# Summing squares of three token groups on VectorE and ScalarE instead of TensorE, with part of the rounding moved to GpSimd

## The chip, the cores and the metric

One core of a Trainium2 chip runs the whole program. The metric is device time in microseconds (us). Engines are named PE or TensorE (matmuls), DVE or VectorE, ACT or ScalarE, POOL or GpSimd, and SP (the engine that issues most DMAs).

## The reference

2048 tokens (4 x 512) of 1024 features go through two post-norm layers. All tensors are float32.

```
attn = einsum('ds,td->st', w1, w2) * sparse_mask
x = layernorm(x + gelu(einsum('bds,st->bdt', x, attn) + b2))
w = dequantised weight: a 4-bit code per entry, looked up in a table per output row
    (an 8-bit table is used for tokens whose norm is over 64)
x = layernorm(x + einsum('bsi,oi->bso', x, w) + bias)
layernorm(x) = (x - mean(x)) / sqrt(var(x) + 1e-5)
```

Below, z is x + gelu(...), the input of the first layernorm. Its variance needs, for each token, the sum of z and the sum of z squared over 1024 features.

## The kernel before

Features lie on the 128 partitions, in KB = 8 blocks; tokens lie along the free axis in GROUPS = 4 groups of 512, or TILES = 16 tiles of 128. Each float32 operand of a large matmul is split in a rounded part (hi) and the remainder (lo), and three products are summed: hi x hi, hi x lo, lo x hi.

The program runs in five stages; a list of instructions per engine is written by hand, and each engine goes through its list in order, waiting on semaphores.

1. To about 44 us: loads, and the masked product of w1 and w2 (L430).
2. To about 93 us: the mixing matmuls and gelu of the four groups (`own`, `beside`, `excess`; gelu at L706). `add_x` on GpSimd issues the DMAs that add x to gelu's output (L1377).
3. From 93 to 155 us: the first quarter of the output columns. For each tile j TensorE does `early_part(0, j)`: 24 matmuls (L559 to L561) of 256 columns or so. One tile ahead of it goes `tile_squares(j + 1)`: 8 matmuls (L542) of hi with hi and lo side by side, whose diagonals hold the sums of squares. VectorE reads them with `read_squares` (L1097) into `zsq`. In the same loop ScalarE rounds z (`make_z_hi`, L767) and VectorE makes the remainder (`make_z_lo`, L1034) by the list `FIRST_Z`; and both decode the weights, block by block, in `DECODE` = 11 steps each: ScalarE makes leaves (L724), VectorE merges them with copy_predicated (L992) and makes bit planes (L977). `FIRST_STEPS` and `SECOND_STEPS` say how many steps stand beside each tile. ScalarE also saves each part (`save`, L817). Decoded blocks are transposed on TensorE by `turn(b)` (L498), which waits for `add_identity` (L1004) of its block. GpSimd makes mean and 1/sqrt(var) of each tile (`tile_statistics1`, L1329 to L1344) and, after the last, finds tokens of high norm (`find_high`, L1361 to L1371, with a power of 16 columns at L1367).
4. From 155 to about 216 us: the second quarter of the columns and, for tiles 0 to 3, the third, with the rest of the decode.
5. From 216 us: the last stage. Four tiles of 24 matmuls of 256 columns, then eleven of 24 matmuls of 512 columns, and the last tile in two halves. TensorE has four banks for the tiles: tile j waits for `biased`, the second `add_bias` of tile j - 4.

In the last stage the four slower engines form a loop around each tile j:

```
VectorE: add_bias(j, 1)                 (L1112, waits for the tile's matmuls)
GpSimd:  mean_of_tile2(j)               (L1349, L1351, wait for add_bias)
ScalarE: square2(j)                     (L827, waits for the mean)
GpSimd:  rstd_of_tile2(j)               (L1356, L1358, wait for the square)
VectorE: normalise2(j)                  (L1117, waits for rstd)
```

VectorE's list for one tile is `add_bias(j, 0)`, `normalise2(j - 1)`, `add_bias(j, 1)`, so a second half of tile j + 1 stands behind the normalisation of tile j. GpSimd's list is `rstd_of_tile2(j - 1)`, `mean_of_tile2(j)`. The last tile has its own end (`last_part`, L1156; `normalise_last`, L1168).

## Time and profile before

| | us |
|---|---|
| median of 3 runs | 307.38 |
| the three runs | 307.62, 307.38, 307.0 |
| span of the profiled execution, first to last instruction | 303.5 |
| TensorE busy | 289.2 (95%) |
| VectorE busy | 196.6 (65%) |
| ScalarE busy | 183.9 (61%) |
| GpSimd busy | 107.2 (35%) |

The profile gives the profiled execution by its span alone; its own time stands among the three runs without being marked. The median lies 3.9 us above the span: what lies before the first and after the last instruction. Busy time is the union of an engine's instructions. Since matmuls are pipelined, the duration of one matmul is longer than the pace at which they follow each other.

### The profile page before, as it was taken

Reading aid. Unit: us, or ns where it says so; the run is one execution under the profiler, and the core shown is the slowest. Engines: PE = TensorE matmul, PEld = TensorE weight load, DVE = VectorE, ACT = ScalarE, POOL = GpSimd, SP = SyncE. Lnnn points to the kernel's source line nnn. Section 1 sums busy time; section 2 is a strip of 40 time slices with the busy share of each in tenths; the row PEclk is TensorE's granted clock in tenths of the full one; section 3 lists DMA queues with packets and bytes.
Section 4 is the critical chain, followed back from the end, with each engine's and each line's share of the span. In section 5 each row is a group of like instructions: output and inputs, shape, how many; then the busy total and the mean of one; then the engine's idle time right before and its main releaser. Section 6 shows DMA issues by size and latency. Waiting matters only on the chain.

```text
span 303.5 us, 5064 instructions
## 1 busy us (share of the span) xinstructions
PE 289.2 (95%) x1907; PEld 253.9 (84%) x1907; DVE 196.6 (65%) x351; ACT 183.9 (61%) x244; POOL 107.2 (35%) x179
## 2 busy tenths in 40 slices
PE   7899998999999999999999999999999999999990
PEld 3788766666769999999999999999998888788780
DVE  2669998997868978898776785504135345344362
ACT  1965458988998967976986979341144453312210
POOL 4000002343344977798788200000033333323321
PEclk9999999999999999999999999999999999999996
DMA  6999999999999301111101111119237875444223
GB/s 222 398 355 356 377 383 294 247 260 227 207 193 200 87 21 37 35 37 35 37 35 38 52 45 44 54 36 257 91 129 250 265 253 199 172 153 158 104 101 118
DMA packets 28480, 49.78 MB, mean 164 GB/s; under 512 B 2464, under 2 KB 11936, under 8 KB 28448
## 3 DMA queue, kind: packets, MB, share of 16 engines
q1 hardware_dynamic: 23536, 40.79, 38.9%
q0 software_dynamic: 4352, 8.39, 15.4%
q8 instruction: 17, 0.28, 0.4%
q10 hardware_dynamic: 560, 0.20, 0.3%
q14 instruction: 15, 0.12, 0.1%
HBM read 36.79 MB, written 12.58 MB: 163 GB/s over the span
## 4 chain that ended last, share of the span: by engine, by line
PE 78%; SPq 7%; DVE 5%; DMA 3%; ACT 2%; issue 2%; POOL 1%; POOLq 0%; DVEq 0%
PE acc L559 20%; PE acc L561 19%; PE acc L560 19%; PE acc L542 5%; PE acc L488 4%; DMA w<-in_w2d 3%; PE acc L463 2%; SPq L273 2%; PE acc L498 2%; PE acc L465 2%; PE acc L464 2%; SPq L272 1%; SPq L277 1%; PE acc L430 1%; PE acc L475 1%
## 5 line engine op out<-in xcount | busy, mean ns | idle before, releaser
L559 PE MATMUL acc<-lin,zz 128*128 128x256 f32 (+2 forms) x424 | 130.3, 307 | 0.3 <-issue 0.3
L561 PE MATMUL acc<-lin,zz 128*128 128x256 f32 (+2 forms) x424 | 129.9, 306 | 0.0
L560 PE MATMUL acc<-lin,zz 128*128 128x256 f32 (+2 forms) x424 | 129.7, 306 | 0.0
L559 PEld LDWEIGHTS acc<-lin,zz 128*128 128x128 f32 x424 | 80.1, 189 | 4.6 <-issue 0.5
L560 PEld LDWEIGHTS acc<-lin,zz 128*128 128x128 f32 x424 | 80.3, 189 | 4.0
L561 PEld LDWEIGHTS acc<-lin,zz 128*128 128x128 f32 x424 | 80.2, 189 | 4.1
L724 ACT ACTIVATE leaf<-planes,lut,flip 128x1024 f32<-128x1024 uint8 x56 | 67.5, 1239 | 1.3 <-DVE dest L992 1.3
L992 DVE COPY_PREDICATED leaf<-planes,leaf 128x1024 f32<-128x1024 uint8 x32 | 43.4, 1358 | 12.7 <-ACT leaf L724 11.9
L1377 POOL DMA_DIRECT2D z<-in_xr x16 | 19.5, 1221 | 71.0 <-ACT z L706 69.6
L827 ACT ACTIVATE junk<-rows,cols 128x1024 bf16<-128x1024 f32 x15 | 17.2, 1150 | 41.6 <-POOL cols L1351 41.6
L1349 POOL TENSOR_TENSOR cols<-cols 128x1 f32<-128x1 f32 x15 | 9.5, 633 | 77.7 <-DVE rows L1112 77.7
L1117 DVE TENSOR_SCALAR rows<-rows,cols 128x1024 f32<-128x1024 f32 x15 | 12.2, 813 | 37.9 <-POOL cols L1358 37.9
L992 DVE COPY_PREDICATED dest<-planes,leaf 128x1024 f32<-128x1024 uint8 x24 | 32.6, 1359 | 3.8 <-ACT leaf L724 2.3
L430 PE MATMUL acc<-w,w 128*128 128x272 f32 (+1 forms) x128 | 28.5, 381 | 2.2 <-DMA w<-in_w2d 2.2
L430 PEld LDWEIGHTS acc<-w,w 128*128 128x128 f32 x128 | 23.5, 191 | 7.5 <-DMA w<-in_w2d 4.0
L706 ACT ACTIVATE z<-acc,b 128x512 f32<-128x512 f32 x32 | 20.4, 693 | 4.2 <-PE acc L490 4.2
L1034 DVE TENSOR_TENSOR zz<-z,zz 128x1024 fp32r<-128x1024 f32 x16 | 19.4, 1226 | 5.0 <-ACT zz L767 5.0
L817 ACT ACTIVATE parts<-acc 128x258 f32<-128x258 f32 (+1 forms) x32 | 12.1, 379 | 13.6 <-PE acc L561 13.5
L965 DVE TENSOR_TENSOR x_lo<-z,x_hi 128x1024 fp32r<-128x1024 f32 x16 | 19.0, 1223 | 0.3
L1112 DVE SCALAR_TENSOR_TENSOR rows<-acc,cols,bias_bc 128x512 f32<-128x512 f32 x15 | 11.2, 748 | 11.2 <-PE acc L561 11.2
L542 PE MATMUL acc<-zz 128*128 128x256 f32 x128 | 18.0, 284 | 0.1
L822 ACT ACTIVATE off_band<-off_band 128x896 f32<-128x896 f32 x8 | 7.6, 952 | 15.5 <-DMA off_band<-in_mask_rest 15.5
(108 smaller groups left out, 430.9 us busy)
## 6 DMA issues: line engine op xcount, KB each, us to landing
z<-in_xt SPq DMA_DIRECT2D x16, 512.0 KB, 8.8
z<-in_xr POOLq DMA_DIRECT2D x16, 512.0 KB, 8.3
out_rows<-rows SPq DMA_DIRECT2D x15, 512.0 KB, 2.9
out_rows<-parts SPq DMA_DIRECT2D x32, 128.0 KB, 1.7
rows<-out_rows SPq DMA_DIRECT2D x16, 256.0 KB, 2.6
w<-in_w1d SPq DMA_DIRECT2D x7, 512.0 KB, 9.0
off_band<-in_mask_rest SPq DMA_DIRECT2D x8, 448.0 KB, 4.1
w<-in_w2d SPq DMA_DIRECT2D x3, 584.0 KB, 9.4
```

The source lines that it names most:

```text
L430: return nc.tensor.matmul(unit_bank(b)[:, places_of(b)], w1[:, d, b * P:(b + 1) * P], w2[:, d, first:end], start=d == 0, stop=d == KB - 1)
L542: last = nc.tensor.matmul(acc[:, bank, 0:2 * P].rearrange("p (a c) -> p a c", c=P), hi(k), gram_of(k), start=k == 0, stop=k == KB - 1)
L559: nc.tensor.matmul(bank, hi, w_hi, start=k == 0, stop=False)
L560: nc.tensor.matmul(bank, hi, w_lo, start=False, stop=False)
L561: last = nc.tensor.matmul(bank, lo, w_hi, start=False, stop=k == KB - 1)
L706: nc.scalar.activation(z[:, g, t, :], unit_bank(t), ACT.Gelu, bias=b2[:, t:t + 1]).then_inc(gelu_done, 1)
L724: nc.scalar.activation(to, planes[:, b % 2, 0, :], ACT.Identity, bias=lut[:, b, 2 * i:2 * i + 1], scale=flip[:, b, i:i + 1]).then_inc(leaf ...
L827: nc.scalar.activation(junk[:, :], rows[:, j % 4, :], ACT.Square, bias=neg_mean2[:, j:j + 1], accum_out=sq2[:, j:j + 1]).then_inc(squared2, 1)
L965: nc.vector.tensor_tensor(x_lo[:, 2 * r:2 * r + 2, :], z[:, g, 2 * r:2 * r + 2, :], x_hi[:, 2 * r:2 * r + 2, :].bitcast(f32), ALU.subtract ...
L992: nc.vector.copy_predicated(to, planes[:, b % 2, plane, :], leaf[:, other, :]).then_inc(merged, 1)
L1034: nc.vector.tensor_tensor(zz[:, 0, g, 2 * r:2 * r + 2, :], z[:, g, 2 * r:2 * r + 2, :], zz[:, 1, g, 2 * r:2 * r + 2, :].bitcast(f32), ALU. ...
L1377: nc.gpsimd.dma_start(z[:, g, 2 * r:2 * r + 2, :], xr[g, 2 * r:2 * r + 2].rearrange("k p n -> p k n"), accum_op=ALU.add).then_inc(residual ...
```

## The change

- For groups 1 to 3, TensorE's `tile_squares` is gone: only the four tiles of group 0 keep it (`GRAM_TILES` = 4). `STATS_AHEAD` stays 2.
- In its place each of these groups has eight steps (`SUM_STEPS`): VectorE adds hi and lo back together for a pair of blocks (`make_whole`, 128 x 1024), ScalarE squares that in place (`square_whole`), VectorE adds it up (`add_squares`, 128 x 1024) and folds the last sum to 128 x 512 (`fold_squares`). Four `make_whole`, three `add_squares` and one `fold_squares` per group. TensorE then sums over the partitions with four matmuls against a column of ones (`group_squares`), VectorE copies the four columns out (`read_sums`), and GpSimd makes the statistics of the whole group (`group_statistics1`, ending in the power that gives rstd).
- Group 1's steps stand ahead of the last stage, between the last two blocks of the decode. Group 2's stand behind tiles 1 to 5 of the last stage and group 3's behind tiles 6 to 9. `group_squares` stands behind tiles 1, 6 and 10, `read_sums` and `group_statistics1` behind tiles 2, 6 and 10; `find_high` now follows the statistics of group 3, behind tile 10.
- z of groups 2 and 3 is rounded by GpSimd (`round_z`, eight casts of 128 x 1024) instead of ScalarE. They stand ahead of all statistics in GpSimd's list.
- `FIRST_STEPS` and `SECOND_STEPS` spread the same 65 decode steps anew.

The diff, cut to its core:

```diff
@@ -68,6 +68,12 @@
...
     STATS_AHEAD = 2
+    GRAM_TILES = PER_GROUP
+    SQUARE_BANK = {1: 5, 2: 6, 3: 7}
+    SQUARES_BEHIND = {1: 1, 6: 2, 10: 3}
+    STATISTICS_BEHIND = {2: 1, 6: 2, 10: 3}
+    SUM_STEPS = {1: ((2, 0),), 2: ((2, 1),), 3: ((2, 2), (2, 3)), 4: ((2, 4), (2, 5)), 5: ((2, 6), (2, 7)),
+                 6: ((3, 0), (3, 1)), 7: ((3, 2), (3, 3)), 8: ((3, 4), (3, 5)), 9: ((3, 6), (3, 7))}
@@ -77,8 +83,9 @@
...
     FIRST_Z = [((1, 0), (1, 1)), ((1, 2),), ((1, 3),)] + [((2 + n // PAIRS, n % PAIRS),) for n in range(2 * PAIRS)] + [()] * 5
-    FIRST_STEPS = [2, 2, 2, 1, 2, 2, 2, 1, 2, 2, 2, 2, 3, 2, 3, 2]
-    SECOND_STEPS = [2] * 15 + [3]
+    FIRST_STEPS = [2] * 13 + [1, 2, 2]
+    SECOND_STEPS = [2, 2, 2, 3, 2, 2, 2, 2, 2, 2, 3, 2, 2, 2, 2, 2]
+    FIRST_ROUNDED_BY_POOL = GROUPS // 2
@@ -123,6 +130,8 @@
...
         parts = at("parts", 160.25, [8, WIDE], f32)
+        whole = [at(f"whole{n}", kib, [2, GROUP], f32) for n, kib in enumerate((160.25, 196.3125, 164.28125))]
+        square_sum = at("square_sum", 194.3125, [GROUP], f32)
...
@@ -503,7 +514,7 @@
...
                 elif b == KB - 1:
-                    pe.wait_ge(squares_read, TILES)
+                    pe.wait_ge(squares_read, GRAM_TILES)
@@ -587,10 +598,17 @@
...
+            def group_squares(g):
+                pe.wait_ge(squares_added, PAIRS * g)
+                for c in range(PER_GROUP):
+                    last = nc.tensor.matmul(acc[:, SQUARE_BANK[g], c:c + 1], square_sum[:, c * P:(c + 1) * P], one_col,
+                                            start=True, stop=True)
+                last.then_inc(gram_done, 1)
...
             for j in range(TILES):
-                if STATS_AHEAD <= j + 1 < TILES:
+                if STATS_AHEAD <= j + 1 < GRAM_TILES:
@@ -618,6 +636,8 @@
...
                     linear_part(j, 2, 2).then_inc(tile_done, 1)
+                if j in SQUARES_BEHIND:
+                    group_squares(SQUARES_BEHIND[j])
@@ -762,8 +782,6 @@
...
                     act.wait_ge(mix_made, KB)
-                if g == GROUPS // 2 and r == 0:
-                    act.wait_ge(mixed, HALVES * GROUPS)
@@ -812,7 +830,7 @@
...
                     if m < TILES + 8:
-                        act.wait_ge(var1, 4 * (m - 8) + 1)
+                        act.wait_ge(mean1, m - 7)
@@ -822,6 +840,12 @@
...
+            def square_whole(g, r):
+                n = PAIRS * (g - 1) + r
+                act.wait_ge(whole_made, n + 1)
+                part = whole[WHOLE_IN[r]][:, :, :]
+                nc.scalar.activation(part, part, ACT.Square).then_inc(squared1, 1)
@@ -829,18 +853,26 @@
...
                 for g, r in FIRST_Z[j]:
-                    make_z_hi(g, r)
+                    if g < FIRST_ROUNDED_BY_POOL:
+                        make_z_hi(g, r)
...
             make_lin_hi(LAST_PAIR)
+            square_whole(1, 0)
+            square_whole(1, 1)
             make_lin_hi(LAST_PAIR + 1)
+            square_whole(1, 2)
+            square_whole(1, 3)
...
                 square2(j)
+                for g, n in SUM_STEPS.get(j, ()):
+                    if n in WHOLE_STEPS:
+                        square_whole(g, WHOLE_STEPS.index(n))
@@ -1030,7 +1062,10 @@
...
             def make_z_lo(g, r):
-                dve.wait_ge(z_hi_made, PAIRS * g + r + 1)
+                if g < FIRST_ROUNDED_BY_POOL:
+                    dve.wait_ge(z_hi_made, PAIRS * g + r + 1)
+                else:
+                    dve.wait_ge(z_rounded, PAIRS * (g - FIRST_ROUNDED_BY_POOL) + r + 1)
@@ -1100,7 +1135,7 @@
...
                 if h == 0:
-                    dve.wait_ge(rstd1, j + 1)
+                    dve.wait_ge(rstd1, j // PER_GROUP + 1)
@@ -1131,18 +1166,66 @@
...
+            def make_whole(g, r):
+                if (g, r) == (1, 0):
+                    for slot in range(4):
+                        dve.wait_ge(spilled[slot], 16 * (EARLY_PARTS // 8))
+                if (g, r) == (1, 2):
+                    for slot in range(4, 8):
+                        dve.wait_ge(spilled[slot], 16 * (EARLY_PARTS // 8))
+                if r == 0 and g > 1:
+                    dve.wait_ge(squares_added, PAIRS * (g - 1))
+                elif r == 3:
+                    dve.wait_ge(squares_added, PAIRS * (g - 1) + 1)
+                pair = slice(2 * r, 2 * r + 2)
+                nc.vector.tensor_tensor(whole[WHOLE_IN[r]][:, :, :], zz[:, 0, g, pair, :].bitcast(f32),
+                                        zz[:, 1, g, pair, :].bitcast(f32), ALU.add).then_inc(whole_made, 1)
+            def add_squares(g, r):
+                dve.wait_ge(squared1, PAIRS * (g - 1) + r + 1)
+                if r > 1:
+                    dve.wait_ge(squares_added, PAIRS * (g - 1) + r - 1)
+                total = whole[0][:, :, :]
+                nc.vector.tensor_tensor(total, total, whole[WHOLE_IN[r]][:, :, :], ALU.add).then_inc(squares_added, 1)
+            def fold_squares(g):
+                dve.wait_ge(squares_added, PAIRS * g - 1)
+                if g > 1:
+                    dve.wait_ge(gram_done, GRAM_TILES + g - 1)
+                nc.vector.tensor_tensor(square_sum[:, :], whole[0][:, 0, :], whole[0][:, 1, :], ALU.add).then_inc(
+                    squares_added, 1)
+            def sum_step(g, n):
+                if n in WHOLE_STEPS:
+                    make_whole(g, WHOLE_STEPS.index(n))
+                elif n == 7:
+                    fold_squares(g)
+                else:
+                    add_squares(g, (3, 5, 6).index(n) + 1)
+            def read_sums(g):
+                dve.wait_ge(gram_done, GRAM_TILES + g)
+                nc.vector.tensor_copy(zsq[:, PER_GROUP * g:PER_GROUP * (g + 1)],
+                                      acc[:, SQUARE_BANK[g], 0:PER_GROUP]).then_inc(squares_read, 1)
...
             for j in range(TILES):
-                if STATS_AHEAD <= j + 1 < TILES:
+                if STATS_AHEAD <= j + 1 < GRAM_TILES:
...
                 done = decode_steps(SECOND_STEPS[j], done)
+            sum_step(1, 0)
+            sum_step(1, 1)
             make_lin_lo(LAST_PAIR)
+            sum_step(1, 2)
+            sum_step(1, 3)
             make_lin_lo(LAST_PAIR + 1)
+            for n in range(4, 8):
+                sum_step(1, n)
@@ -1173,6 +1256,10 @@
...
                 add_bias(j, 1)
+                for g, n in SUM_STEPS.get(j, ()):
+                    sum_step(g, n)
+                if j in STATISTICS_BEHIND:
+                    read_sums(STATISTICS_BEHIND[j])
@@ -1336,11 +1423,25 @@
...
-            def tile_statistics1(j):
-                c = slice(j, j + 1)
-                pool.wait_ge(squares_read, j + 1)
+            def tile_mean1(j):
                 pool.wait_ge(saved, j + 1)
-                statistics1(c, parts[:, j % 8, QUARTER:QUARTER + 1], var1, 4 * j)
+                nc.gpsimd.tensor_scalar(mean[:, j:j + 1], parts[:, j % 8, QUARTER:QUARTER + 1], 1.0 / D, None,
+                                        ALU.mult).then_inc(mean1, 1)
+            def group_statistics1(g):
+                c = slice(PER_GROUP * g, PER_GROUP * (g + 1))
+                if g == 0:
+                    pool.wait_ge(squares_read, GRAM_TILES)
+                    pool.wait_ge(mean1, TILES)
+                else:
+                    pool.wait_ge(squares_read, GRAM_TILES + g)
+                nc.gpsimd.tensor_tensor(mean_sq[:, c], mean[:, c], mean[:, c], ALU.mult).then_inc(var1, 1)
+                nc.gpsimd.tensor_scalar(var[:, c], zsq[:, c], 1.0 / D, None, ALU.mult).then_inc(var1, 1)
+                pool.wait_ge(var1, 4 * g + 2)
+                nc.gpsimd.tensor_tensor(var[:, c], var[:, c], mean_sq[:, c], ALU.subtract).then_inc(var1, 1)
+                pool.wait_ge(var1, 4 * g + 3)
+                nc.gpsimd.tensor_scalar(mean_sq[:, c], var[:, c], EPS, None, ALU.add).then_inc(var1, 1)
+                pool.wait_ge(var1, 4 * g + 4)
@@ -1385,14 +1486,27 @@
...
                     nc.gpsimd.memset(lin[:, 0, 1, :, QUARTER:WIDE].bitcast(f32), 0.0).then_inc(ones_made, 1)
+            def round_z(g, r):
+                pool.wait_ge(residual_done[r], 16 * (g + 1))
+                if (g, r) == (FIRST_ROUNDED_BY_POOL, 0):
+                    pool.wait_ge(mixed, HALVES * GROUPS)
+                nc.gpsimd.tensor_copy(zz[:, 1, g, 2 * r:2 * r + 2, :], z[:, g, 2 * r:2 * r + 2, :]).then_inc(z_rounded, 1)
+            for g in range(FIRST_ROUNDED_BY_POOL, GROUPS):
+                for r in range(PAIRS):
+                    round_z(g, r)
             for j in range(TILES):
-                tile_statistics1(j)
-            pool.wait_ge(rstd1, TILES)
-            find_high(slice(0, TILES), norm_step, 0, high_made)
+                tile_mean1(j)
+            group_statistics1(0)
...
                 mean_of_tile2(j)
+                if j in STATISTICS_BEHIND:
+                    group_statistics1(STATISTICS_BEHIND[j])
+                    if STATISTICS_BEHIND[j] == GROUPS - 1:
+                        pool.wait_ge(rstd1, GROUPS)
+                        find_high(slice(0, TILES), norm_step, 0, high_made)
```

The rows of an engine's list below are in the form line, operation, output and inputs, size, and the semaphores that it waits for. Tiles in them: `zz` is z's hi and lo, `cols` the small columns of statistics, `rows` a tile's output, `acc` PSUM.

GpSimd's list ahead of the last stage. Before, behind the last DMA of `add_x`:

```order
L1377 DMA z<-in_xr 128x2x512 [waits residual_done3,gelu_done]
L1329 TENSOR_SCALAR cols<-parts 128x1 [waits saved,squares_read]
L1331 TENSOR_TENSOR cols<-cols 128x1 [waits var1]
L1333 TENSOR_SCALAR cols<-cols 128x1 [waits var1]
L1336 TENSOR_SCALAR cols<-cols 128x1 [waits var1]
L1344 TENSOR_TENSOR cols<-cols 128x1 [waits var1]
```

With the change, from the casts of group 2 (the first cast, ahead of these, waits for `mixed` and `residual_done0`):

```order
L1493 CAST zz<-z 128x1024 [waits residual_done0]
L1493 CAST zz<-z 128x1024 [waits residual_done1]
L1493 CAST zz<-z 128x1024 [waits residual_done2]
L1493 CAST zz<-z 128x1024 [waits residual_done3]
L1428 TENSOR_SCALAR cols<-parts 128x1 [waits saved] x16
L1438 TENSOR_TENSOR cols<-cols 128x4 [waits mean1,squares_read]
L1439 TENSOR_SCALAR cols<-cols 128x4
L1441 TENSOR_TENSOR cols<-cols 128x4 [waits var1]
```

Eight casts have come ahead of the first statistic; the per-tile statistics have become one mean per tile, and one set of five instructions for the group.

VectorE's list in the last stage, around one tile. Before:

```order
L1112 SCALAR_TENSOR_TENSOR rows,cols<-rows,cols,bias_bc 128x512 [waits reloaded3,rstd1]
L1117 TENSOR_SCALAR rows<-rows,cols 128x1024 [waits rstd2m]
L1112 SCALAR_TENSOR_TENSOR rows,cols<-acc,cols,bias_bc 128x512 [waits tile_done]
L1112 SCALAR_TENSOR_TENSOR rows,cols<-rows,cols,bias_bc 128x512 [waits reloaded0,rstd1]
L1117 TENSOR_SCALAR rows<-rows,cols 128x1024 [waits rstd2m]
```

With the change, tile 5 and the start of tile 6 (L1147 is `add_bias`, L1152 `normalise2`, L1189 `add_squares`, L1195 `fold_squares`, L1181 `make_whole`, L1208 `read_sums`):

```order
L1147 SCALAR_TENSOR_TENSOR rows,cols<-acc,cols,bias_bc 128x512 [waits tile_done]
L1189 TENSOR_TENSOR whole_71<-whole_71,whole_72 128x1024 [waits squares_added,squared1]
L1195 TENSOR_TENSOR square_sum<-whole_71 128x512 [waits gram_done,squares_added]
L1147 SCALAR_TENSOR_TENSOR rows,cols<-rows,cols,bias_bc 128x512 [waits reloaded2,rstd1]
L1152 TENSOR_SCALAR rows<-rows,cols 128x1024 [waits rstd2m]
L1147 SCALAR_TENSOR_TENSOR rows,cols<-acc,cols,bias_bc 128x512 [waits tile_done]
L1181 TENSOR_TENSOR whole_71<-zz 128x1024 [waits squares_added]
L1181 TENSOR_TENSOR whole_72<-zz 128x1024
L1208 COPY cols<-acc 128x4 [waits gram_done]
```

Between the two halves of `add_bias` of neighbouring tiles stand two more instructions, and behind tile 6 a copy from PSUM too.

GpSimd's list in the last stage, tile 10, with the change (L1452 is the second half of `mean_of_tile2`, L1457 the first of `rstd_of_tile2`, L1438 to L1445 `group_statistics1`, L1462 to L1472 `find_high`):

```order
L1452 TENSOR_SCALAR cols<-cols 128x1 [waits mean2]
L1438 TENSOR_TENSOR cols<-cols 128x4 [waits squares_read]
L1439 TENSOR_SCALAR cols<-cols 128x4
L1441 TENSOR_TENSOR cols<-cols 128x4 [waits var1]
L1443 TENSOR_SCALAR cols<-cols 128x4 [waits var1]
L1445 TENSOR_TENSOR cols<-cols 128x4 [waits var1]
L1462 TENSOR_TENSOR cols<-cols 128x16 [waits rstd1]
L1464 TENSOR_TENSOR cols<-cols 128x16 [waits norm_step]
L1466 TENSOR_SCALAR cols<-cols 128x16 [waits norm_step]
L1468 TENSOR_TENSOR cols<-cols 128x16 [waits norm_step]
L1470 TENSOR_SCALAR cols<-cols 128x16 [waits norm_step]
L1472 TENSOR_SCALAR cols<-cols 128x16 [waits norm_step]
L1457 TENSOR_SCALAR cols<-cols 128x1 [waits sq2]
```

Eleven instructions stand between the mean of tile 10 and its rstd, where there were none.

## Rows read from the trace of the kernel before

**Rows 1.** The profile page: span and busy time of each engine.

```profile
span 303.5 us, 5064 instructions
PE 289.2 (95%) x1907; PEld 253.9 (84%) x1907; DVE 196.6 (65%) x351; ACT 183.9 (61%) x244; POOL 107.2 (35%) x179
```

**Rows 2.** Stages: window, its length; busy PE, PEld, DVE, ACT, POOL; PEclk, DMA share, GB/s.

```profile
91.30:155.40 64.10, 63.76 (x531) 63.59 (x532) 54.71 (x97) 52.54 (x65) 49.94 (x71) 1.00 0.25 59
216.00:290.00 74.00, 74.00 (x368) 61.79 (x367) 30.95 (x71) 24.60 (x42) 22.45 (x56) 1.00 0.50 174
```

**Rows 3.** The chain that ended last, first quarter: start, us, what.

```profile
96.92 0.95 PE acc L542 x8
100.75 0.95 PE acc L542 x8
```

**Rows 4.** VectorE from tile 4's read_squares to the last make_z_lo: all, then L1097 alone.

```profile
105.57:135.01 29.44, 29.44 (x248) 29.44 (x247) 24.95 (x48) 22.78 (x28) 23.37 (x39) 1.00 0.11 37
105.57:135.01 29.44, 3.91 (x16) 1.00 0.11 37
```

**Rows 5.** VectorE's timeline at its end: start, us, instruction.

```profile
133.80 1.21 DVE L1034 TENSOR_TENSOR zz<-z,zz 128x1024 fp32r<-128x1024 f32 x1
```

**Rows 6.** Groups of instructions by line: count, busy, mean ns, idle before.

```profile
L1316 POOL MEMSET mix_raw<- 128x896 f32 x1 | 0.8, 844 | 0.0
L1318 POOL MEMSET eye<- 128x256 f32 x1 | 0.3, 311 | 0.0
```

**Rows 7.** GpSimd's small instructions in the first quarter (timeline).

```profile
118.37 1.13 POOL L1336 TENSOR_SCALAR cols<-cols 128x1 f32<-128x1 f32 x1
119.58 1.50 POOL L1344 TENSOR_TENSOR cols<-cols 128x1 f32<-128x1 f32 x1
...
141.01 0.22 POOL L1336 TENSOR_SCALAR cols<-cols 128x1 f32<-128x1 f32 x1
141.31 0.57 POOL L1344 TENSOR_TENSOR cols<-cols 128x1 f32<-128x1 f32 x1
```

**Rows 8.** VectorE beside the first two of these (timeline).

```profile
118.20 1.23 DVE L1034 TENSOR_TENSOR zz<-z,zz 128x1024 fp32r<-128x1024 f32 x1 [0.26 <-ACT zz L767]
119.34 1.36 DVE L992 COPY_PREDICATED leaf<-planes,leaf 128x1024 f32<-128x1024 uint8 x1
```

**Rows 9.** VectorE's timeline in the last stage: tiles 2 and 3.

```profile
228.64 0.75 DVE L1112 SCALAR_TENSOR_TENSOR rows<-acc,cols,bias_bc 128x512 f32<-128x512 f32 x1
229.31 0.75 DVE L1112 SCALAR_TENSOR_TENSOR rows<-rows,cols,bias_bc 128x512 f32<-128x512 f32 x1
...
232.64 0.81 DVE L1117 TENSOR_SCALAR rows<-rows,cols 128x1024 f32<-128x1024 f32 x1 [2.58 <-POOL cols L1358]
233.37 0.75 DVE L1112 SCALAR_TENSOR_TENSOR rows<-acc,cols,bias_bc 128x512 f32<-128x512 f32 x1
```

**Rows 10.** GpSimd between these, tile 2 (timeline).

```profile
229.47 0.63 POOL L1349 TENSOR_TENSOR cols<-cols 128x1 f32<-128x1 f32 x1 [1.60 <-DVE rows L1112]
230.19 0.22 POOL L1351 TENSOR_SCALAR cols<-cols 128x1 f32<-128x1 f32 x1
...
231.76 0.19 POOL L1356 TENSOR_SCALAR cols<-cols 128x1 f32<-128x1 f32 x1 [1.36 <-ACT junk L827]
232.04 0.57 POOL L1358 TENSOR_TENSOR cols<-cols 128x1 f32<-128x1 f32 x1
```

**Rows 11.** VectorE: add_bias(j, 1) of tiles 0, 10 and 14, then last_part (timeline).

```profile
219.16 0.75 DVE L1112 SCALAR_TENSOR_TENSOR rows<-acc,cols,bias_bc 128x512 f32<-128x512 f32 x1 [7.33 <-PE acc L561]
...
267.16 0.75 DVE L1112 SCALAR_TENSOR_TENSOR rows<-acc,cols,bias_bc 128x512 f32<-128x512 f32 x1 [0.61 <-PE acc L561]
...
289.67 0.75 DVE L1112 SCALAR_TENSOR_TENSOR rows<-acc,cols,bias_bc 128x512 f32<-128x512 f32 x1 [0.81 <-PE acc L561]
...
294.94 0.48 DVE L1156 SCALAR_TENSOR_TENSOR rows<-acc,cols,bias_bc 128x256 f32<-128x256 f32 x1
```

**Rows 12.** The power of 16 columns in find_high on GpSimd (timeline).

```profile
164.22 4.04 POOL L1367 TENSOR_TENSOR cols<-cols 128x16 f32<-128x16 f32 x1
```

6 lines of the change are left out of this document (4 added, 2 removed).

## The prediction

> **What bounds the kernel now.** I read the page's first part, then the busy time by stage, then the chain that ended last, and then the timelines of VectorE and GpSimd in the two stages that the change touches. TensorE is busy for 289.2 us of a span of 303.5 [rows 1], and in the first quarter (91.3 to 155.4) and in the last stage it has no gap [rows 2]. The reader is to see there that VectorE is near its limit in the first quarter (54.7 of 64.1 us) and not in the last stage (31.0 of 74.0). The chain shows `tile_squares` on the path: 0.95 us for eight matmuls, one set every 3.83 us [rows 3], so 2.88 us is left for a part of 24 matmuls.
>
> The last stage needs a second reading, because a busy TensorE hides a loop that is almost as long. From one `add_bias(j, 1)` to the next, for tiles 2 and 3, is 4.73 us (228.64 to 233.37) [rows 9]. Inside it VectorE issues the first half of the next tile 0.67 us later, then sits idle for 2.58 us until rstd is there. GpSimd takes the sum at +0.83 us and gives the mean at +1.77 (230.19 + 0.22), ScalarE squares, and GpSimd ends rstd at +3.97 (232.04 + 0.57) [rows 10]. So the loop of tiles, 4.73 us, stands against TensorE's 5.63 us per tile ((289.67 - 267.16) / 4) [rows 11]; tiles 0 to 3 are half as long for TensorE, so the loop starts the stage behind and catches up near tile 10, where VectorE's row 267.16 again waits for TensorE. The loop has 0.9 us to spare per tile, no more.
>
> **Removed from TensorE.** Twelve `tile_squares` at 0.95 us are 11.4 us [rows 3], all on the path, if something else doesn't take their place: **-11.4**. Three `group_squares` of four one-column matmuls come in the last stage. No such matmul stands in the rows; the set of eight at 0.95 us bounds one set of four from above, nothing bounds it from below, so 0 to 0.95 each. They lie on TensorE while, by what follows, the loop is the bound, so I count 0.
>
> **The casts on GpSimd (first quarter).** Eight casts of 128 x 1024 stand ahead of every statistic. GpSimd's memsets give 0.844 us for 896 columns and 0.311 for 256 [rows 6], that is 0.83 ns per column and 0.10 us fixed; a small GpSimd instruction that reads takes 0.22 [rows 7]. 0.22 + 1024 x 0.83 ns = 1.07 us for one cast, an estimate; 0.95 (a memset of that size) and 2.0 (twice the rate per column) are its ends. Eight are 8.5 us.
>
> Does this hide? GpSimd and VectorE aren't independent. L1336 takes 0.22 us when VectorE is quiet and 1.13 us when it starts at 118.37 within VectorE's L1034 (118.20 to 119.43): it ends at 119.50, 0.07 us after it. L1344 takes 0.57 us at rest and 1.50 when it starts under a copy_predicated [rows 7, 8]. Both of VectorE's instructions have two inputs in SBUF. So one waits for the other. That VectorE in turn stands still while GpSimd reads 1024 columns is in no row, as GpSimd has no long read before; its price lies between 0 and all 8.5 us. The Trainium skill (SBUF — State Buffer, Who interferes with whom) calls the shared pair of ports an exclusive lock: whichever of the two starts first has it for the whole instruction. The rows agree for one direction; by the rule all eight casts are taken out of VectorE's time.
>
> VectorE's slack is small. From its read_squares at 105.57 to the end of the last `make_z_lo` (133.80 + 1.21 = 135.01) it is busy 24.95 us, of which 3.91 are read_squares that go away [rows 4, 5]. By the new `FIRST_STEPS` two more decode steps (merges, 1.36 us and some each [rows 8]) come ahead of that point: 24.95 - 3.91 + 2.9 = 23.9 us, so it would be reached at 129.5. TensorE without the squares gets to part 12, which needs it, at 104.6 + 9 x 2.88 + 0.9 (one turn) = 131.4. Slack 1.9 us against 8.5: a stall of 6.6. A little of the casts falls where VectorE waits or reads PSUM; I take **+6.0**, with 0 (VectorE isn't held) and 14 (casts of 2.0 us) as ends. ScalarE loses eight roundings, and it isn't the late one here.
>
> **Group 1's sums** stand where VectorE sat idle 7.33 us before tile 0's second half [rows 11]; eight steps of 1.2 us or less, some ahead of the last saved parts. The first `add_bias` of the last stage moves by nothing: 0.
>
> **Groups 2 and 3: the loop gets longer.** Behind `add_bias(j, 1)` now stand one or two additions with both inputs in SBUF. L1034 has that shape (128 x 1024, two SBUF inputs): 1.23 us, and the next starts 1.14 after its start [rows 8]. VectorE's own work would fit the idle 2.58 us. But GpSimd's first instruction is ready 0.83 us behind `add_bias`, VectorE's addition started at 0.68, and by rows 7 it waits for its end. Two additions: they run from 0.68 to 1.90 and 1.82 to 3.04; L1349 ends at 1.98, L1351 starts at 2.06 under the second and ends at 3.12 instead of 1.77. Everything behind moves by 1.35: a loop of **6.07**. One addition: L1351 then falls under the next `add_bias(j + 1, 0)` (1.82 to 2.57) and ends at 2.65: **5.60**.
>
> Three tiles carry statistics too. `group_statistics1` is five instructions of 0.2 to 0.3 us, the last a power of 4 columns, between 0.57 us (one column) and a quarter of 4.04 [rows 7, 12]; with 0.08 between them, 2.1 us. It sits on GpSimd between mean and rstd, where ScalarE's square hides 1.4 of it. Behind tile 2 (one addition, then the copy): mean at 2.9, then 2.1, 0.85 (rstd, 231.76 to 232.61 [rows 10]) and 0.8 (rstd to the next second half, 232.61 to 233.37 [rows 9]), together **6.65**. Behind tile 6 (two, mean at 3.2): **6.95**. Behind tile 10 `find_high` follows as well: five instructions of 0.2 to 0.3 us with their distances, 1.6, and a power of 16 columns. That took 4.04 us [rows 12], but up to two merges of 1.36 may be in it, as in rows 7; I take 2.2 for it, 3.8 in all, with 2.8 and 5.6 as ends. The mean at 2.08, then 2.1, 3.8, 0.85 and 0.8 give **9.6**. Before, `find_high` stood in nobody's way.
>
> The sum over the 14 loops from tile 0 to 14: 4.73 + 5.60 + 6.65 + 3 x 6.07 + 6.95 + 3 x 6.07 + 9.6 + 3 x 4.73 = 84.1 us. Before, tile 0 to 14 took 289.67 - 219.16 = 70.5 [rows 11]. The end follows tile 14 at the same distance (294.94 - 289.67 = 5.27, which is a loop and the flags). **+13.6**. The loop is the bound and TensorE waits: `group_squares(2)` behind tile 6 needs `fold_squares(2)`, which VectorE reaches at loop 5 plus 2.5 us, that is 31.6 us behind tile 0, while TensorE is there after 25.5 + 0.5. It isn't added; it is the same lateness seen from TensorE.
>
> **Sum**: -11.4 + 6.0 + 13.6 = +8.2 us on a span of 303.5, so 311.7, and on the median of 307.38 **315.6 us**; the median lies 3.9 above the span, and I keep that distance.
>
> **Rivals.**
> 1. *Nothing holds anything.* VectorE's additions fit its idle time and GpSimd's small instructions slip past; the casts hide. Loops 1, 3 to 5 and 7 to 9 stay 4.73, 2 becomes 5.9, 6 becomes 6.9 (it waits for `read_sums`), 10 stays 9.6: 74.4, or +3.9. The sum is -11.4 + 3.9 = -7.5: **299.9 us, faster**. It decides if GpSimd's sum behind tile 3 ends by +1.5 us. Against it speak rows 7 and 8. Chance 0.20, for what I can't see in rows of another stage.
> 2. *Held in the last stage alone.* GpSimd's casts take only VectorE's gaps, or ScalarE's relief pays for them: -11.4 + 13.6 = +2.2, **309.6 us**. The first quarter then shows no gap on TensorE. Chance 0.15.
> 3. *Slow casts.* 2 us each: 16 us out of VectorE, a stall of 14: +16.2, **323.6 us**. The GPSIMD Engine Reference of the Trainium skill (Engine selection) calls one-input work there roughly line-rate, which speaks against this. Chance 0.08.
>
> The forecast has 0.57, with an error of some 4 us: the lengths of the power instructions and of the stalls.
>
> **How the numbers follow.** A measurement of this kernel can tell about 0.2% (0.6 us) from no change. Rival 1 is faster; of rival 2 and the lower tail of the forecast a few per cent fall under 307. Faster 0.22, same 0.03, slower 0.75. The range runs from 302, which takes in the slower part of rival 1, to 321, above which lie most of rival 3 and a tail of the forecast: about 0.2 outside. The forecast's own range is 311 to 320.
>
> **What would show it.** Right: TensorE idle before part 12 (and perhaps part 4) in the first quarter; L1493 near 1.1 us and VectorE's two-input instructions pushed apart by it; in the last stage L1450 and L1452 at a microsecond or more in tiles 1 to 9, 6.1 us between second halves, near 9.6 behind tile 10, and TensorE waiting for VectorE's fold behind tile 6. Wrong: TensorE's busy time in the last stage without a gap, L1452 still 0.22 us, or casts that leave VectorE's pace untouched. If TensorE stays busy throughout, the first quarter ends 11 us earlier and rival 1 holds.

## The result, and the profile after

| | before | changed |
|---|---|---|
| median, runs of one comparison (us) | 307.5 (307.0 to 307.67, 4 runs) | 316.33 (315.84 to 316.68, 4 runs) |
| ratio, 95% interval | | 1.0305 (1.0288 to 1.0322) |
| span of the profiled execution | 303.5 | 314.0 (own time 316.11) |

The change costs 8.8 us. The forecast was 315.6 with a range of 302 to 321 and 0.75 on slower. All ratios, here and below, leave out executions that lie over 1.5% above the fastest of the same kernel, while medians and ranges keep them.

In the changed kernel `add_bias` is L1147, `normalise2` L1152, `make_whole` L1181, `add_squares` L1189, `fold_squares` L1195, `read_sums` L1208, the mean of a tile L1450 and L1452 (before L1349 and L1351), its rstd L1457 and L1459, `find_high` L1462 to L1472, the casts L1493, `make_z_lo` L1069, `group_squares` L604, the matmuls L570 to L572. First the page's busy times, to set beside [rows 1]:

```profile
span 314.0 us, 4876 instructions
PE 286.8 (91%) x1835; PEld 250.0 (80%) x1835; DVE 224.3 (71%) x354; ACT 186.7 (59%) x248; POOL 103.9 (33%) x143
```

TensorE has 72 matmul records fewer (the 96 of twelve `tile_squares` are gone, 24 of three `group_squares` have come) but only 2.4 us less busy time, and it is busy for 91% where it was for 95%. The chain that ended last tells who took over:

```profile
PE 37%; DVE 19%; POOL 14%; issue 11%; ACT 8%; SPq 7%; DMA 3%; POOLq 0%; DVEq 0%
```

Before, the same line had PE at 78% and POOL at 1%.

Next the busy time of each engine in three stretches of the first quarter (a gap and what follows it) and two of the last stage. The columns are the stretch, its length, and then busy us and instructions of each engine, the granted clock of TensorE, the DMA share and GB/s:

```profile
108.00:112.00 4.00, 0.09 (x2) 0.01 (x1) 3.90 (x6) 2.73 (x5) 0.00 (x0) 1.00 0.01 2
112.00:118.00 6.00, 6.00 (x37) 6.00 (x38) 6.00 (x14) 3.56 (x5) 4.45 (x2) 0.72 0.09 33
118.00:138.00 20.00, 19.75 (x165) 19.54 (x163) 19.66 (x26) 15.38 (x21) 12.25 (x7) 1.00 0.13 43
240.00:246.30 6.30, 1.01 (x6) 0.48 (x4) 4.63 (x9) 3.12 (x5) 3.16 (x5) 1.00 0.67 206
246.30:252.00 5.70, 5.70 (x18) 4.83 (x19) 4.06 (x7) 2.29 (x4) 2.60 (x4) 0.50 0.65 222
```

TensorE stands for 4 us at 108 and for 5.3 at 241, and both times it comes back at a lower granted clock: 0.72 of full speed over the next 6 us, and 0.50, the lower of its two levels (1.2 GHz of 2.4), over the next 5.7. At 0.72, 28% of those 6 us are lost: 1.7 us. In the stretches of before no such gap stands [rows 2]. The timeline of TensorE shows what it waited for (start, duration, engine, line, operation, count, and in brackets the idle time before and its releaser):

```profile
111.99 0.39 PE L570 MATMUL acc<-lin,zz 128*128 128x258 f32 x1 [3.91 <-DVE zz L1069]
217.30 0.95 PE L604 MATMUL acc<-cols,square_sum 128*128 128x1 f32 x8
246.26 1.86 PE L604 MATMUL acc<-cols,square_sum 128*128 128x1 f32 x8 [5.29 <-DVE square_sum L1195]
```

The first gap is part 4, which waits for the z_lo of group 1. GpSimd's and VectorE's timelines of that place:

```profile
94.67 7.41 POOL L1493 CAST zz<-z 128x1024 fp32r<-128x1024 f32 x7
102.32 1.75 POOL L1493 CAST zz<-z 128x1024 fp32r<-128x1024 f32 x1 [0.24 <-DMA z<-in_xr]
```

```profile
94.95 10.19 DVE L1069 TENSOR_TENSOR zz<-z,zz 128x1024 fp32r<-128x1024 f32 x2
105.07 1.34 DVE L1024 COPY_PREDICATED leaf<-planes,leaf 128x1024 f32<-128x1024 uint8 x1
```

Seven casts follow one another in 7.41 us, 1.06 each (my estimate from the memsets was 1.07). VectorE's two instructions, which took 2.36 us at this place before, fill 10.19. The row groups the two; the timeline of 96 to 100 us alone shows the first by itself:

```profile
94.95 8.21 DVE L1069 TENSOR_TENSOR zz<-z,zz 128x1024 fp32r<-128x1024 f32 x1
```

It starts 0.28 us behind the first cast and ends at 103.16, 1.08 us behind the end of the seventh (102.08): it got its turn when the row was over. Of its 8.21 us, 7.0 are standing. The second one runs beside the eighth cast, and both are stretched, to about 2.0 and 1.75 us.

Now the loop of tiles. Starts of `add_bias(j, 1)` in tiles 0 to 14 were 214.64, 219.41, 225.01, 231.45, 237.53, 243.59, 249.24, 256.64, 262.71, 268.78, 274.43, 284.66, 289.42, 294.16 and 298.90. One loop with two additions, on VectorE and then GpSimd (set it beside [rows 9, 10]):

```profile
237.53 0.75 DVE L1147 SCALAR_TENSOR_TENSOR rows<-acc,cols,bias_bc 128x512 f32<-128x512 f32 x1
238.19 1.22 DVE L1181 TENSOR_TENSOR whole<-zz 128x1024 f32<-128x1024 f32 x1
239.33 1.22 DVE L1189 TENSOR_TENSOR whole<-whole,whole 128x1024 f32<-128x1024 f32 x1
...
242.86 0.81 DVE L1152 TENSOR_SCALAR rows<-rows,cols 128x1024 f32<-128x1024 f32 x1 [1.64 <-POOL cols L1459]
243.59 0.74 DVE L1147 SCALAR_TENSOR_TENSOR rows<-acc,cols,bias_bc 128x512 f32<-128x512 f32 x1
```

```profile
238.36 1.11 POOL L1450 TENSOR_TENSOR cols<-cols 128x1 f32<-128x1 f32 x1 [1.60 <-DVE rows L1147]
239.55 1.08 POOL L1452 TENSOR_SCALAR cols<-cols 128x1 f32<-128x1 f32 x1
241.99 0.19 POOL L1457 TENSOR_SCALAR cols<-cols 128x1 f32<-128x1 f32 x1 [1.36 <-ACT junk L851]
242.26 0.56 POOL L1459 TENSOR_TENSOR cols<-cols 128x1 f32<-128x1 f32 x1
```

L1450 ends at 239.47, just behind the addition of 238.19 to 239.41; L1452 ends at 240.63, just behind that of 239.33 to 240.55. Two one-column instructions take 2.19 us where they took 0.85. Behind tile 10 stand the statistics and `find_high`:

```profile
279.39 2.93 POOL L1468 TENSOR_TENSOR cols<-cols 128x16 f32<-128x16 f32 x1
...
283.32 0.57 POOL L1459 TENSOR_TENSOR cols<-cols 128x1 f32<-128x1 f32 x1
```

```profile
283.93 0.81 DVE L1152 TENSOR_SCALAR rows<-rows,cols 128x1024 f32<-128x1024 f32 x1 [8.00 <-POOL cols L1459]
```

The span can be cut in three: up to tile 0's second half, the fourteen loops up to tile 14's, and the rest. The same cut serves for every experiment (the starts are read from each kernel's VectorE timeline):

| kernel | tile 0 at | loops | rest | span |
|---|---|---|---|---|
| before | 219.16 | 70.51 | 13.8 | 303.5 |
| changed | 214.64 | 84.26 | 15.1 | 314.0 |
| casts_back | 212.62 | 84.36 | 15.3 | 312.3 |
| psum_operand | 214.71 | 75.18 | 17.1 | 307.0 |
| mean_on_dve | 214.00 | 76.87 | 15.3 | 306.2 |
| find_high_spread | 213.94 | 81.83 | 15.0 | 310.8 |
| casts_alone | 228.16 | 70.50 | 15.2 | 313.9 |
| casts_spaced | 212.49 | 84.20 | 17.1 | 313.8 |
| three_mended | 211.67 | 75.35 | 16.5 | 303.5 |
| bias_first | 214.68 | 83.09 | 14.8 | 312.6 |
| old_tables | 208.56 | 76.90 | 14.6 | 300.1 |
| last_group_cast | 214.04 | 78.50 | 16.6 | 309.1 |
| last_group_cast_stats | 214.02 | 73.80 | 14.9 | 302.7 |
| changed_old_tables | 214.83 | 84.31 | 15.6 | 314.7 |

So the change took 4.5 us off up to tile 0 and put 13.75 on in the loops. The rest differs by up to 3.3 us between profiled executions, without a pattern that I could find. From tile 14 to the issue of the last two stores it is the same work, 8.9 us before and after (289.67 to 298.59, 298.90 to 307.84); from the issue of the first of the last two stores to the end it was 4.9 us before, 6.2 after and 8.2 in psum_operand. So single spans are compared by the first two columns, and times by medians. The profiled execution of last_group_cast is its longest, 310.88 us against a lowest of 304.25, and its row is to be read with that in mind. What lengthens the last stores was not tried.

### The profile page after: what moved, and what is told of

Read it like the earlier page. It is cut to its first block, busy times and chain, and to the rows that moved or that the text cites. A ratio compares the mean times of both kernels' runs of the same rounds, so it can differ in the third digit from the quotient of the medians.

```text
span 314.0 us, 4876 instructions
## 1 busy us (share of the span) xinstructions
PE 286.8 (91%) x1835; PEld 250.0 (80%) x1835; DVE 224.3 (71%) x354; ACT 186.7 (59%) x248; POOL 103.9 (33%) x143
## 4 chain that ended last, share of the span: by engine, by line
PE 37%; DVE 19%; POOL 14%; issue 11%; ACT 8%; SPq 7%; DMA 3%; POOLq 0%; DVEq 0%
PE acc L570 8%; PE acc L572 8%; PE acc L571 8%; ACT junk L851 5%; POOL cols L1450 4%; DVE zz L1069 3%; DVE rows L1147 3%; PE acc L499 3%; DMA w<-in_w2d 3%; DVE leaf L1024 3%; POOL cols L1459 3%; POOL cols L1452 3%; SPq L284 2%; PE acc L474 2%; DVE dest L1024 2%
## 5 line engine op out<-in xcount | busy, mean ns | idle before, releaser
L570 PE MATMUL acc<-lin,zz 128*128 128x256 f32 (+2 forms) x424 | 132.5, 313 | 4.5 <-DVE zz L1069 4.2
L572 PE MATMUL acc<-lin,zz 128*128 128x256 f32 (+2 forms) x424 | 131.4, 310 | 0.0
L571 PE MATMUL acc<-lin,zz 128*128 128x256 f32 (+2 forms) x424 | 131.1, 309 | 0.0
L570 PEld LDWEIGHTS acc<-lin,zz 128*128 128x128 f32 x424 | 81.5, 192 | 9.3 <-DVE zz L1069 4.6
L571 PEld LDWEIGHTS acc<-lin,zz 128*128 128x128 f32 x424 | 81.5, 192 | 4.1
L572 PEld LDWEIGHTS acc<-lin,zz 128*128 128x128 f32 x424 | 81.3, 192 | 4.3
L1024 DVE COPY_PREDICATED leaf<-planes,leaf 128x1024 f32<-128x1024 uint8 x32 | 43.6, 1362 | 13.8 <-ACT leaf L744 13.0
L1450 POOL TENSOR_TENSOR cols<-cols 128x1 f32<-128x1 f32 x15 | 13.8, 922 | 81.6 <-DVE rows L1147 81.6
L1152 DVE TENSOR_SCALAR rows<-rows,cols 128x1024 f32<-128x1024 f32 x15 | 12.2, 813 | 38.4 <-POOL cols L1459 38.4
L1428 POOL TENSOR_SCALAR cols<-parts 128x1 f32<-128x1 f32 x16 | 24.0, 1507 | 24.7 <-ACT parts L835 24.5
L441 PE MATMUL acc<-w,w 128*128 128x272 f32 (+1 forms) x128 | 29.3, 390 | 2.0 <-DMA w<-in_w2d 2.0
L441 PEld LDWEIGHTS acc<-w,w 128*128 128x128 f32 x128 | 24.3, 196 | 7.3 <-DMA w<-in_w2d 3.4
L1069 DVE TENSOR_TENSOR zz<-z,zz 128x1024 fp32r<-128x1024 f32 x16 | 27.4, 1725 | 3.6 <-ACT zz L785 3.6
L474 PE MATMUL acc<-x_hi,mix_hi 128*128 128x512 f32 x32 | 14.0, 437 | 1.7 <-ACT z L726 0.9
L1181 DVE TENSOR_TENSOR whole<-zz 128x1024 f32<-128x1024 f32 x12 | 14.5, 1221 | 0.1
```

Of the source, the lines that this page charges most:

```text
L441: return nc.tensor.matmul(unit_bank(b)[:, places_of(b)], w1[:, d, b * P:(b + 1) * P], w2[:, d, first:end], start=d == 0, stop=d == KB - 1)
L474: nc.tensor.matmul(bank, hi, x_hi[:, t, :], start=True, stop=False)
L570: nc.tensor.matmul(bank, hi, w_hi, start=k == 0, stop=False)
L571: nc.tensor.matmul(bank, hi, w_lo, start=False, stop=False)
L572: last = nc.tensor.matmul(bank, lo, w_hi, start=False, stop=k == KB - 1)
L1024: nc.vector.copy_predicated(to, planes[:, b % 2, plane, :], leaf[:, other, :]).then_inc(merged, 1)
```

## The experiments

Each began with the changed kernel, except where it says otherwise. Times are medians with their lowest and highest run, ratios those to the kernel before on the same chip.

### What the casts cost: casts_back

```diff
-    FIRST_ROUNDED_BY_POOL = GROUPS // 2
+    FIRST_ROUNDED_BY_POOL = GROUPS
...
+                if g == GROUPS // 2 and r == 0:
+                    act.wait_ge(mixed, HALVES * GROUPS)
```

Expected:

> The changed kernel with the eight roundings of groups 2 and 3 back on ScalarE and none on GpSimd; all else as changed. Theory (a cast on GpSimd holds the port, so VectorE's first two-input instruction waited from 94.95 to 102.3 us and TensorE stood still before part 4): VectorE's make_z_lo take 1.2 us each again, TensorE has no 3.9 us gap at 108 us and no half clock behind it, and the first quarter gives back about 6 us, less up to 3 us that ScalarE, with 8.5 us more work, may cost: 311 to 313 us. Rival (the stall comes from the new spread of decode steps against a faster TensorE, whoever rounds): 316 us, with the gap in place.

Measured: 313.58 us (313.0 to 314.07), ratio 1.0198 (1.0167 to 1.023). 2.7 us less than the changed kernel, all of it up to tile 0 (2.0); the loops are the same to 0.1 us. But the stall is not gone, it has moved. TensorE's timeline:

```profile
134.49 0.57 PE L570 MATMUL acc<-lin,zz 128*128 128x258 f32 x1 [2.89 <-DVE zz L1071]
```

Part 4 runs without a gap, and part 12 waits 2.89 us for the last z_lo of group 3. The granted clock over the 5.6 us behind it (134.4 to 140) is 0.70. The end of the chain that led there (start, duration, what) goes through a leaf and a rounding of ScalarE and through VectorE:

```profile
129.72 1.01 issue
130.73 1.23 ACT leaf L744
131.96 0.27 ACT parts L837
132.23 0.96 ACT zz L787
133.21 1.24 DVE zz L1071
134.49 0.57 PE acc L570
```

So with its squares gone TensorE reaches part 12 before the two other engines have its input ready, and the casts aren't the only cause. The rival of this experiment, that the new spread of decode steps stalls TensorE whoever rounds, holds in part: the 316 us and the gap at part 4 that it named did not come, a gap at part 12 did.

### Whether VectorE's two SBUF inputs hold GpSimd: psum_operand

The additions of groups 2 and 3 take one of their two inputs from a bank of PSUM that holds other data. The variances of groups 2 and 3 are therefore not computed rightly, and `read_sums` scales what it copies, so that they stay positive. Number, order and size of the instructions stay; VectorE's additions last as long as before.

```diff
+            def in_psum():
+                return acc[:, GRAM_BANKS[0]:GRAM_BANKS[0] + 1, :].broadcast_to([P, 2, HALF])
...
-                nc.vector.tensor_tensor(whole[WHOLE_IN[r]][:, :, :], zz[:, 0, g, pair, :].bitcast(f32),
-                                        zz[:, 1, g, pair, :].bitcast(f32), ALU.add).then_inc(whole_made, 1)
+                other = zz[:, 0, g, pair, :].bitcast(f32) if g == 1 else in_psum()
+                nc.vector.tensor_tensor(whole[WHOLE_IN[r]][:, :, :], zz[:, 1, g, pair, :].bitcast(f32), other,
+                                        ALU.add).then_inc(whole_made, 1)
```

`add_squares` and `fold_squares` in the same way. Expected:

> The changed kernel, but the additions for groups 2 and 3 in the last stage read one of their two inputs from a PSUM bank instead of SBUF, and the sums are scaled so that they stay positive: the variances of groups 2 and 3 are not computed rightly, the instructions, their sizes and order are the same. Theory (two SBUF inputs on VectorE hold GpSimd's small instructions back): L1450 and L1452 fall back to about 0.63 and 0.22 us, the loops with additions from 6.07 to about 4.75 us, and the sum of the 14 loops from 84.3 to about 76: about 308 us. Rival (VectorE's own 2.3 us of work in the loop, or the semaphores of the sums, make it longer): loops stay near 6.07, 316 us.

Measured: 308.64 us median of 10 runs (lowest 307.61; one of them lies far out, at 398.6), ratio 1.0041 (1.002 to 1.0062). The same loop as above, VectorE and GpSimd:

```profile
234.38 0.74 DVE L1147 SCALAR_TENSOR_TENSOR rows<-acc,cols,bias_bc 128x512 f32<-128x512 f32 x1
235.05 1.21 DVE L1185 TENSOR_TENSOR whole<-zz,acc 128x1024 f32<-128x1024 f32 x1
236.18 1.21 DVE L1194 TENSOR_TENSOR whole<-whole,acc 128x1024 f32<-128x1024 f32 x1
...
238.72 0.74 DVE L1147 SCALAR_TENSOR_TENSOR rows<-acc,cols,bias_bc 128x512 f32<-128x512 f32 x1
```

```profile
235.20 0.19 POOL L1456 TENSOR_TENSOR cols<-cols 128x1 f32<-128x1 f32 x1 [1.65 <-DVE rows L1147]
235.48 0.22 POOL L1458 TENSOR_SCALAR cols<-cols 128x1 f32<-128x1 f32 x1
```

The additions last 1.21 us as before (1.22), but GpSimd's two instructions now run in 0.19 and 0.22 us under them, and the loop is 4.34 us in place of 6.06. The fourteen loops together are 75.18 us in place of 84.26, so 9.1 of the 13.75 us that the change added go with this alone; TensorE's wait before `group_squares(2)` falls from 5.29 to 0.35 us with them. VectorE's time is the same, its hold on GpSimd is gone: this is the cleanest pair of the study. I had expected 4.75 us a loop, since I took 0.63 us for L1456. That was a hold too: before, L1349 stood beside `add_bias(j + 1, 0)`, which also has two inputs in SBUF [rows 9, 10]; here an addition with one input in PSUM stands there, and L1456 takes 0.19. In the loop shown VectorE has no idle time left, so it is as long as VectorE's own work. The Trainium skill (SBUF — State Buffer, Who interferes with whom) says that a VectorE instruction with two SBUF inputs contends with a GpSimd instruction that reads SBUF, and calls the shared pair of ports an exclusive lock. These rows agree: 1.11 and 1.08 us for GpSimd's two with both inputs in SBUF, 0.19 and 0.22 with one in PSUM.

### The mean on VectorE: mean_on_dve

```diff
+            def mean_of_tile2(j):
+                c = slice(j, j + 1)
+                dve.wait_ge(biased, 2 * j + 2)
+                nc.vector.tensor_scalar(neg_mean2[:, c], sum2_first[:, c], sum2_second[:, c], -1.0 / D, ALU.add,
+                                        ALU.mult).then_inc(mean2, 2)
...
                 add_bias(j, 1)
+                mean_of_tile2(j)
```

and GpSimd's two instructions go. Expected:

> The changed kernel with mean_of_tile2 as one VectorE instruction of one column behind add_bias instead of two on GpSimd. Theory (the loop over four engines is what the end hangs on, and GpSimd's part behind add_bias is where it is held): the mean is there 1.0 us after the start of add_bias instead of 1.8 to 3.1, loops of about 4.7 us with additions and 4.0 without, TensorE is the bound of the last stage again but for tile 10: 304 to 306 us. Rival (TensorE's waits for the folded sums or a port elsewhere decide): above 311 us.

Measured: 308.58 us (305.71 to 310.36), ratio 1.0032 (1.0001 to 1.0063). 7.7 us less, but short of the 304 to 306 us expected: the loops are 4.03 us without additions, as expected, and 4.3 with one, but 5.17 with two, where I had counted on 4.7. GpSimd's rstd shows the reason:

```profile
236.53 0.95 POOL L1457 TENSOR_SCALAR cols<-cols 128x1 f32<-128x1 f32 x1 [3.20 <-ACT junk L851]
237.57 0.93 POOL L1459 TENSOR_TENSOR cols<-cols 128x1 f32<-128x1 f32 x1
```

L1457 took 0.19 us and now takes 0.95, since it comes 2.0 us sooner (2.4 us behind the second half, where it was 4.5) and lands under VectorE's second addition (236.22 to 237.44). L1459, 0.93 us, lands under the next `add_bias` in the same way. One hold went, a smaller one came. The 10.1 us behind tile 10 are nearly as they were, and so is the first quarter.

### find_high in pieces: find_high_spread

The six steps of `find_high` (16 columns, behind tile 10) are made per group of four columns, in three pieces behind three tiles.

```diff
-                    if STATISTICS_BEHIND[j] == GROUPS - 1:
-                        pool.wait_ge(rstd1, GROUPS)
-                        find_high(slice(0, TILES), norm_step, 0, high_made)
+                if j - 1 in STATISTICS_BEHIND:
+                    find_high_piece(STATISTICS_BEHIND[j - 1], 0)
+                if j - 2 in STATISTICS_BEHIND:
+                    find_high_piece(STATISTICS_BEHIND[j - 2], 1)
+                if j - 3 in STATISTICS_BEHIND:
+                    find_high_piece(STATISTICS_BEHIND[j - 3], 2)
```

Expected:

> The changed kernel with find_high done per group of four columns, in three pieces behind the next three tiles, instead of all 16 columns behind tile 10. Theory (nothing is behind tile 10 that could absorb it): the loop of tile 10 falls from 10.23 to about 5.6 us, the others stay, since each piece of 0.3 to 1.0 us fits under ScalarE's square: 311.5 us. Rival (the loop is behind anyway and TensorE or the stores set the end): 315 to 316 us.

Measured: 312.58 us (312.48 to 313.36), ratio 1.0179 (1.0149 to 1.0209), 3.7 us less. The loop behind tile 10 falls from 10.23 to 5.60 us (-4.6). Of that 2.2 come back: 0.4 behind tiles 4 and 8, where the power of the pieces stands, and 1.8 in the last two loops, 5.63 us each in place of 4.74. That is TensorE's pace per tile [rows 11], and VectorE waits 0.80 us for it in each of the two: with the loop no longer held behind tile 10, TensorE is the late one at the end again.

### Is it the casts alone: casts_alone

This is the kernel before, with the casts of groups 2 and 3 on GpSimd and nothing else (`FIRST_ROUNDED_BY_POOL`, `round_z` and the two waits of the diff). Expected:

> The kernel before, with one change: z of groups 2 and 3 is rounded by GpSimd, as in the changed kernel; the squares stay with TensorE. Theory (the casts block VectorE's z_lo of group 1 until 107 us, and this costs TensorE time only because the square matmuls that used to stand ahead of part 4 are gone): the twelve square groups, five of them ahead of part 4 at 0.95 us, cover the 3.9 us, so 307 to 309 us, with a gap of at most 1 us before part 4, while VectorE's first z_lo of the quarter still stands about 8 us. Rival (moving the casts costs its 6 us wherever TensorE stands): 312 to 315 us, with a gap of 2 us and more before part 4 or part 12. Second rival (they help, because ScalarE is relieved): under 306.5 us.

Measured: 315.72 us (315.11 to 315.8), ratio 1.0277 (1.0248 to 1.0306). **My theory fell**: this edit alone costs as much as the whole change. The loops are those of before (70.50); tile 0 comes at 228.16, 9.0 us later. VectorE's z_lo stands as in the changed kernel, and TensorE:

```profile
94.39 10.20 DVE L1037 TENSOR_TENSOR zz<-z,zz 128x1024 fp32r<-128x1024 f32 x2
```

```profile
96.81 1.12 PE L543 MATMUL acc<-zz 128*128 128x256 f32 x8
100.64 1.12 PE L543 MATMUL acc<-zz 128*128 128x256 f32 x8
111.38 2.08 PE L543 MATMUL acc<-zz 128*128 128x256 f32 x8 [6.74 <-DVE zz L1037]
```

I had counted five sets of squares ahead of part 4 as cover. There is no such cover: `tile_squares(4)` needs the z_lo of group 1 itself and stands ahead of part 3, so TensorE stops at 104.6, with part 3 behind the wait, where the changed kernel stopped at 108.1. The 6.7 us of gap and the lower clock behind it (0.52 over 111.3 to 116, 2.3 us lost) make up the 9.0. Taking the squares away did two things at once: it removed the 11.4 us, and it let part 3 run ahead of the late z_lo.

### One cast at a time: casts_spaced

```diff
             def round_z(g, r):
...
+                pool.wait_ge(z_lo_made, PAIRS * (g - 1) + r + 1)
```

Expected:

> The changed kernel, with each of GpSimd's eight casts held back until VectorE has made the z_lo of the same pair one group earlier, so that no two run back to back. Theory (GpSimd's unbroken row of casts keeps VectorE's first z_lo out for about 8 us, and VectorE is full until 137 us, so that it has no room to win the time back): no VectorE instruction in 94 to 110 us lasts over 3 us, TensorE's 3.9 us before part 4 is gone, and a gap of 3 to 6 us stands before part 8 or part 12 in its place; 313 to 317 us. Rival (the row of casts alone is the fault, spread out they cost nothing): no gap over 1 us in the first quarter, 309 to 311 us.

Measured: 315.24 us (314.81 to 316.15), ratio 1.0267 (1.0232 to 1.0302). VectorE's first z_lo of group 1 are quick again (a later one takes 1.74 us), and GpSimd's casts are the ones that stretch:

```profile
94.18 2.36 DVE L1069 TENSOR_TENSOR zz<-z,zz 128x1024 fp32r<-128x1024 f32 x2
98.89 1.74 DVE L1069 TENSOR_TENSOR zz<-z,zz 128x1024 fp32r<-128x1024 f32 x1
```

```profile
95.58 3.97 POOL L1494 CAST zz<-z 128x1024 fp32r<-128x1024 f32 x2 [1.22 <-DVE zz L1069]
100.76 2.02 POOL L1494 CAST zz<-z 128x1024 fp32r<-128x1024 f32 x1 [1.21 <-DVE zz L1069]
```

The 3.9 us before part 4 is gone, and 3.1 us stand before part 12 in its place, as expected. Tile 0 comes at 212.49, 2.2 us sooner; half of that shows in the median, the rest of the stage having been 2 us longer in the profiled execution. Breaking up the row helps a little and moves the stall. What is left isn't owed to the casts by any run: casts_back, with no cast on GpSimd, has the same stall before part 12 (2.9 us) and tile 0 at 212.62, so up to tile 0 the spaced casts cost no more than casts on ScalarE; the 1.7 us between the two medians lie in the rest (17.1 against 15.3). Spaced casts with the old tables, where part 12 has no stall, were not run.

### The next tile's half first: bias_first

```diff
+            add_bias(0, 0)
             for j in range(LAST):
-                add_bias(j, 0)
...
                 add_bias(j, 1)
+                if j + 1 < LAST:
+                    add_bias(j + 1, 0)
```

Expected:

> The changed kernel, with VectorE's add_bias of the next tile's first half put ahead of the tile's additions of squares. Theory (a loop with sums is as long as VectorE's and GpSimd's steps in a row: the row add_bias second half, additions, add_bias first half, GpSimd's mean, normalise2; with the first half ahead of the additions GpSimd's mean runs beside them only if it needed nothing behind them): the mean of a tile needs both its halves, the second of which already stood ahead of the additions, so only the port decides: loops with two additions 5.5 to 5.8 us in place of 6.07, six of them, and 313 to 315.5 us. Rival (the order of the two makes no difference, since VectorE's sum of work and waits is the same): 315.8 to 317 us, loops 6.0 to 6.1.

Measured: 314.2 us (313.7 to 314.83), ratio 1.0229 (1.0196 to 1.0262); loops of two additions 5.59 to 5.63 us, though the loop behind tile 6 grows from 7.40 to 8.16. L1452 of that kernel, the sum, now falls beside the `add_bias` of the next tile's first half and takes 0.63 us, and only the scaling is held by an addition (1.09). One hold of two is avoided, as the port theory asks, and VectorE's work is the same to the instruction.

### Three mends together: three_mended

casts_back, find_high_spread and mean_on_dve in one kernel. Expected:

> The changed kernel with three parts put otherwise: the casts of groups 2 and 3 back on ScalarE, find_high's six steps spread over three tiles of each group, and the mean of the second layer made by one VectorE instruction in place of two of GpSimd. Theory (the three costs lie on different stretches of the path and add): the single runs took off 2.7, 3.7 and 7.7 us, 14.2 together, so 316.3 - 14.2 = 302 us, 301 to 303.5; loops of VectorE 5.2 us with two additions, 4.3 with one, 4.0 without, and no loop over 8 us. Rival (TensorE becomes the bound again, its busy time being 285 us of 314, or the savings overlap): 305 us and more, with loops of 5.6 us at the end in which TensorE has no gap.

Measured: 305.46 us (303.87 to 308.36, 10 runs), ratio 0.9966 (0.9932 to 1.0), which is not below 1 with certainty. The savings do not add: 10.9 us in place of 14.1. Tile 0 (211.67) and the loops with two additions (5.17) are as expected, but the last four loops are 5.44, 5.46, 5.63 and 5.63 us, and at the end of the last three VectorE waits 1.3 to 1.5 us for TensorE: TensorE is the bound of the end again, as the rival said. So what TensorE lost on the way counts again: 2.9 us before part 12 and 2.0 before `group_squares(2)`.

### The decode steps: old_tables

three_mended with the two tables of the kernel before:

```diff
-    FIRST_STEPS = [2] * 13 + [1, 2, 2]
-    SECOND_STEPS = [2, 2, 2, 3, 2, 2, 2, 2, 2, 2, 3, 2, 2, 2, 2, 2]
+    FIRST_STEPS = [2, 2, 2, 1, 2, 2, 2, 1, 2, 2, 2, 2, 3, 2, 3, 2]
+    SECOND_STEPS = [2] * 15 + [3]
```

Expected:

> The mended kernel (casts on ScalarE, find_high spread, mean on VectorE: 305.5 us) with the decode steps spread as in the kernel before. In it TensorE waits 2.9 us before part 12 for the last z_lo of group 3, behind a chain of ScalarE and VectorE. Theory (ScalarE's and VectorE's work ahead of part 12 is the same sum either way, and it has to fit into the time that TensorE now takes 11.4 us less for): the gap stays between 2 and 4 us, 304.5 to 306.5 us. Rival (the old table, with one step where the casts stand, brings the casts of group 3 sooner): the gap under 1 us, 302 to 303.5 us.

Measured: 302.18 us (300.59 to 302.75), ratio **0.9832** (0.9805 to 0.9859): the best kernel of the study, 4.7 us below the one before. Again my expectation fell and the rival held. TensorE's busy time from the start of the quarter to its end, and further (columns as above):

```profile
91.30:155.40 64.10, 63.59 (x526) 62.98 (x525) 54.57 (x78) 58.44 (x72) 16.91 (x26) 1.00 0.27 64
155.40:208.00 52.60, 52.60 (x444) 52.60 (x444) 36.08 (x43) 35.13 (x47) 1.96 (x4) 1.00 0.26 86
208.00:285.00 77.00, 75.03 (x364) 62.14 (x363) 51.00 (x103) 31.88 (x50) 32.07 (x61) 0.98 0.48 167
```

There is no gap in the first quarter. The new table has 24 decode steps ahead of part 12 and the old one 22, and taking those two steps off ScalarE and VectorE there took the 2.9 us away. Tile 0 comes at 208.56, 10.6 us sooner than before: with nothing in its way the removal of twelve sets of squares brings nearly the 11.4 it was counted at. Each of tiles 10 to 14 has VectorE waiting for TensorE, and the 2.0 us before `group_squares(2)` are still there.

### Half the casts: last_group_cast and last_group_cast_stats

three_mended with `FIRST_ROUNDED_BY_POOL = GROUPS - 1`; the second also puts a group's statistics behind the rstd of the tile on GpSimd:

```diff
-                if j in STATISTICS_BEHIND:
-                    group_statistics1(STATISTICS_BEHIND[j])
                 if j - 1 in STATISTICS_BEHIND:
+                    group_statistics1(STATISTICS_BEHIND[j - 1])
```

Expected:

> The mended kernel (305.5 us) with the casts of group 3 alone on GpSimd, those of group 2 on ScalarE. Theory (a row of four casts keeps VectorE out for about 4 us in place of 8, which part 4 can bear, and ScalarE is relieved of four casts ahead of part 12): no gap over 1 us before part 4, the 2.9 us before part 12 gone or under 1 us, second half of tile 0 at 208 to 210 us in place of 211.7, 302 to 304 us. Rival (VectorE, not ScalarE, is what part 12 waits for, so that 4 us taken from it come back as a gap): a gap of 3 us and more before part 4 or part 12, 305.5 us and more.

> As last_group_cast, and GpSimd makes a tile's rstd ahead of a group's statistics, where the statistics (2.6 us) stood ahead of the rstd and VectorE waited 2.9 us for it behind tiles 2 and 6. Theory (VectorE then reaches the folding of group 2 sooner, and TensorE's 2.0 us before group_squares goes): loops behind tiles 2 and 6 about 4.3 and 5.2 us in place of 6.6 and 7.7, 1.5 to 2 us less than last_group_cast. Rival (TensorE is the bound of the end, and the loops it no longer waits for give nothing): within 0.7 us of last_group_cast, its last four loops 5.4 to 5.6 us each.

Measured: 308.3 us (304.25 to 310.88, 12 runs), ratio 0.9997 (0.9969 to 1.0024), and 304.69 us (303.0 to 305.8), ratio 0.9917 (0.989 to 0.9944). The profiled execution of the first is its longest, so its loops aren't compared; up to tile 0 the two kernels have the same code and agree (214.04, 214.02). Both are 2.4 us later there than three_mended: TensorE waits 0.9 us (1.3 in the second) before part 8 and 3.1 before part 12, and comes back from the latter at a clock of 0.72 over 6 us (0.73), where it kept 1.00 behind the 2.9 us of three_mended. So about 1.1 to 1.5 us are longer waits, and 1.7 the clock. The rival held: with four casts on GpSimd the stall before part 12 is no shorter. Moving the statistics worked as expected in the loops: 4.43 and 5.26 us behind tiles 2 and 6 in place of 6.57 and 7.71, the wait before `group_squares(2)` 0.4 us in place of 2.0. The medians differ by 3.6 us and the ratios by 0.008, or 2.5 us. How much of that is owed to the edit can't be told exactly: the runs of the first spread over 6 us, and its profiled execution, the longest, has half the clock behind `group_squares(2)` as well (0.53, then 0.50, over 242.3 to 248), where the second has 1.00. The same edit on top of old_tables was not run.

### The decode steps in the changed kernel: changed_old_tables

The same edit of the two tables, on the changed kernel itself. Expected:

> The changed kernel with the decode steps spread as before: 22 steps ahead of part 12 in place of 24, the casts of groups 2 and 3 still on GpSimd. On top of the mended kernel the same edit took 3.3 us off, by removing the 2.9 us before part 12. Theory (in the changed kernel TensorE loses its time before part 4, to VectorE's z_lo of group 1 that stands behind GpSimd's seven casts, and waits 0.3 us before part 12): the gap before part 4 stays at 3.5 to 4 us with the half clock behind it, the second half of tile 0 starts at 213.8 to 214.7 us, 315.3 to 316.7 us. Rival (the steps, not the casts, fill VectorE and cost the time in the first quarter): the gap before part 4 under 2 us, start at 212 us or less, 312 to 314 us.

Measured: 316.2 us (315.48 to 316.86), ratio 1.03 (1.0267 to 1.0332): no change, as expected. TensorE's only wait of a microsecond or more in the quarter:

```profile
111.61 0.58 PE L570 MATMUL acc<-lin,zz 128*128 128x258 f32 x1 [4.07 <-DVE zz L1069]
```

Two steps that cost 3 us with the casts on ScalarE cost next to nothing with them on GpSimd, because there TensorE has lost its time before part 4 already and comes to part 12 late enough. The clock hides a little: it is 0.50 over the 6 us behind this gap, 3.0 us lost, where it was 0.72 and 1.7 in the changed kernel. By the profiled executions the old tables may thus save up to 1.3 us up to tile 0 that the clock took back.

## Why the prediction was right, and where it wasn't

**-11.4 for the twelve squares: right to 0.8 us.** old_tables, the kernel in which nothing else holds the first quarter, has tile 0 10.6 us sooner.

**+6.0 for the casts: right in size, wrong in place and reasoning, and so in part luck.** The term held the two added decode steps too: with neither casts on GpSimd nor new tables tile 0 is at 208.56, with both at 214.64, which is 6.1 us. Moving the casts alone, with the old tables, costs 214.83 - 208.56 = 6.3 us. Both figures are good to about 1 us, by which casts_back and three_mended differ there with nearly the same code; the first has the lower clock behind its 2.9 us, the second hasn't. I had them taken out of VectorE's time one by one, with the stall before part 12, "and perhaps part 4". The row showed seven casts with no turn for VectorE between them, z_lo of group 1 8 us late, and the stall before part 4. The stall of 6.6 us that I had summed for part 12 did not come; 3.9 us at part 4 did, and 1.7 us at the lower clock behind it, which I hadn't counted. Nor was the slack of 1.9 us at part 12 right: I took VectorE's work as if nothing made it wait, and casts_back, without any cast on GpSimd, has TensorE waiting 2.9 us there. That GpSimd's casts hold VectorE, which no row of before could show, is shown. And the cost is no property of the casts: 9.0 us with the squares in place (casts_alone), 2.0 with the new tables (casts_back against the changed kernel; 3.0 against three_mended, whose clock stayed up), 6.3 with the old ones. Waits of one engine at several places don't add; each later one is shortened by what was lost earlier.

**ScalarE "isn't the late one here": not refuted for the changed kernel, but it hid a cost.** With the casts back on it, and the new tables, part 12 waits 2.9 us behind a chain through ScalarE. So the two added decode steps had to be weighed against ScalarE's slack as well as VectorE's, and I read the relief of ScalarE as part of why moving the casts costs only 2.0 us net with the new tables; no run tests that by itself.

**Group 1's sums at 0, the three group_squares at 0: not refuted.** The eight records of `group_squares` take 0.95 us in groups 1 and 3, the upper end I gave, and 1.86 in group 2, behind the gap and at half the clock. TensorE, not VectorE's sums of group 1, is what tile 0 waits for: VectorE stands idle 3.99 us before it. While the loop of tiles is the bound that costs nothing; in old_tables, where TensorE is the bound again, it must be part of the end, which was not measured apart.

**+13.6 for the loops: right, +13.75.** By loop, forecast and measured: no addition 4.73 and 4.74 to 4.77; one 5.60 and 5.60; two 6.07 and 6.06 to 6.08, for four of the six; tile 2 6.65 and 6.44; tile 6 6.95 and 7.40; tile 10 9.6 and 10.23. Tiles 5 and 9, where the second addition is the shorter fold, are 5.65, which I had at 6.07. The power of 16 columns was taken at 2.2 us and is 2.93, and a group's five statistics at 2.1 and are 2.55 behind tile 6. These errors of up to 0.6 us cancel, which is luck. The mechanism, small GpSimd instructions waiting for the end of VectorE's two-input ones, is shown by psum_operand: 1.7 us per loop for nothing but the place of one input. Of these 0.4 are a hold that the loops of before had already, so the price of the additions themselves is the 1.33 us by which a loop with two exceeds one without.

**The wait before `group_squares(2)`: right.** 5.29 us for VectorE's fold, behind tile 6 (forecast: VectorE at 31.6 us behind tile 0, TensorE at 26.0; measured end of the wait 246.26 - 214.64 = 31.6). It is followed by the lower clock, 0.50 over 5.7 us, which cost nothing while the loop led: VectorE waits for no matmul from tile 1 to tile 14.

**The distance of the time from the span: wrong, and it helped.** I added 3.9 us to the forecast span of 311.7. The profiled execution of after took 316.11 us for a span of 314.0, a distance of 2.1. In the runs of before that were taken beside the experiments the distance is 1.8 us (a span of 303.5 stands there beside a time of 305.28). So the profiled execution of before took about 305.3 us, below all three shown, and wasn't one of them, as I had assumed. By the right distance of 1.8 to 2.1 the forecast span would have given 313.5 to 313.8 us; adding 3.9 made up for a fast execution without my knowing. That is luck. The measured difference of the medians, 8.8 us, lies close to the forecast +8.2. That of the spans is 10.5, and the cut in three tells where the other 2.3 are: -4.5 up to tile 0 where the forecast had -5.4 (0.9 more), +13.75 in the loops for +13.6 (0.15 more), and +1.3 in the rest for 0.

The rivals: that nothing holds anything (299.9) fell with the first loop that holds an addition, 5.60 us. "Held in the last stage alone" (309.6) is what old_tables with the changed kernel's loops would be, an estimate of 208.56 + 84.3 + 15, or 307.9 of span; it was not run in that form. "Slow casts" fell with the casts at 1.06 us each.

## What to carry to other kernels

Work moved off the bounding engine is paid for by its partners' slack, and that slack is read at each place where the engine waits for them (part 4, part 12, `group_squares`), not as a sum over a stage: two decode steps were free in one version and 3 us in the other. Before VectorE gets instructions with both inputs in SBUF, look at which small GpSimd instructions stand in a chain beside them: each paid up to the whole of VectorE's instruction (1.11 us under one of 1.22). With one of VectorE's inputs in PSUM the fourteen loops fell by 9.1 us; moving the two GpSimd instructions of the mean to VectorE took off 7.4, and left the ones behind them exposed. When one part of a change costs time, test it by itself on both sides, with and without the other parts; here the cost of moving the casts was 2, 6 or 9 us by its company.

## What the runs showed of the hardware that I had not expected

- GpSimd's back-to-back casts kept VectorE's two-input instruction out for their whole row (7.41 us for seven, 8.21 for the one instruction); the two didn't alternate. When each cast had to wait for a VectorE instruction, it was mainly the casts that stretched, from 1.06 to 2.02 us.
- TensorE came back from a wait of 4 to 7 us at a lower granted clock in every trace here that has one: 0.72 over the 6 us behind 3.9, 0.50 over the 6 us behind 4.1 (changed_old_tables), 0.52 over the 4.7 us behind 6.7, 0.50 over the 5.7 us behind 5.3.
- Behind shorter waits it went both ways. Behind 2.9 to 3.1 us it was 0.70 in casts_back and casts_spaced and 0.72 in last_group_cast, but 1.00 in three_mended. Behind the 2.0 us before `group_squares(2)` it stayed 1.00 in three_mended, and fell to 0.53 and 0.50 in last_group_cast. In old_tables it fell only when TensorE had been busy again for some 2 us:

```profile
239.00:242.00 3.00, 3.00 (x9) 2.34 (x8) 2.89 (x7) 2.75 (x5) 0.00 (x0) 0.50 0.96 281
```

- The times of one kernel's executions go with this clock. last_group_cast took 304.25 us with a mean granted clock of 0.993, 306.87 with 0.987, 308.25 with 0.976 and 310.88 with 0.970; three_mended 303.87 with 0.992 and 308.36 with 0.973. In the traces the clock behind a wait of 2 to 3 us took nothing (three_mended), 1.7 us (old_tables, casts_back) or, by my estimate from the shares above, some 3 us (last_group_cast). That these waits make the whole spread isn't shown, since one execution of each kernel has a trace.
- GpSimd's power takes 0.56 us for one column, 1.04 for four and 2.93 for sixteen (L1459, the last step of the statistics, L1468).
- The program ended 4.9 to 8.2 us behind the issue of the first of its last two stores, in kernels with the same end. What sets it stays open.
